# Both attention score products on all rows of the array, with zeros in the spare rows

## The edit

KROWS stays 72, ROWS goes, and TOP = 126 comes. The tiles q_rows and k_rows get 128 rows; the two extra rows (negated maxima, ones) move from rows 72 and 73 to rows 126 and 127. Rows 72 to 125 hold zeros: rows 64 to 127 of all four tiles are cleared once at the start, the first pair by VectorE, the second by GpSimd, and SP waits for both before the DMAs of the ones. The first product reads rows 0 to 125 instead of 0 to 71; the second reads all 128 instead of 74, by the size of the tiles, with no edit of its line.

```diff
-ROWS = KROWS + 2
+TOP = P - 2
...
-        QA = [sb(f"q_rows{i}", [ROWS, CPB, G, CH], BF16) for i in range(2)]
-        KA = [sb(f"k_rows{i}", [ROWS, G, S], BF16) for i in range(2)]
+        QA = [sb(f"q_rows{i}", [P, CPB, G, CH], BF16) for i in range(2)]
+        KA = [sb(f"k_rows{i}", [P, G, S], BF16) for i in range(2)]
...
+        s_spare = [sem(f"spare_rows{i}_cleared") for i in range(2)]
...
+        def clear_spare(memset, i):
+            memset(KA[i][BD:P, :, :].rearrange("p g t -> p (g t)").bitcast(F32), 0.0).then_inc(s_spare[i], 1)
+            memset(QA[i][BD:P, :, :, :].rearrange("p c g t -> p (c g t)").bitcast(F32), 0.0).then_inc(s_spare[i], 1)
...
-                                          QA[g.par][0:KROWS, qb // HQ, j, qb % HQ * P:(qb % HQ + 1) * P],
-                                          KA[g.par][0:KROWS, j, k0 + k:k0 + k + w], start=(at + k) % 512 == 0,
+                                          QA[g.par][0:TOP, qb // HQ, j, qb % HQ * P:(qb % HQ + 1) * P],
+                                          KA[g.par][0:TOP, j, k0 + k:k0 + k + w], start=(at + k) % 512 == 0,
...
+            clear_spare(v.memset, 0)
             in_turn(D_RING, core(), side())
...
             sp.wait_ge(s_ident, 2)
             for i in range(2):
+                sp.wait_ge(s_spare[i], 2)
+            for i in range(2):
                 for j in range(G):
                     for h in range(2):
-                        sp.dma_start(KA[i][KROWS:ROWS, j, h * CH:(h + 1) * CH], k_ones[:, :]).then_inc(s_ones, 16)
+                        sp.dma_start(KA[i][TOP:P, j, h * CH:(h + 1) * CH], k_ones[:, :]).then_inc(s_ones, 16)
...
-                sp.dma_start(QA[g.par][KROWS:ROWS, half, :, :].rearrange("r j (q t) -> r (j q) t", t=P),
+                sp.dma_start(QA[g.par][TOP:P, half, :, :].rearrange("r j (q t) -> r (j q) t", t=P),
                              nrow[half][:, :]).then_inc(s_rows[half], 16)
...
             link(g_.memset(nmax2[:, :, :, :, :].rearrange("p a b c d -> p (a b c d)"), 0.0))
+            clear_spare(g_.memset, 1)
+            pool.wait_ge(s_spare[1], 2)
             root("a0", nscale[:, tiles_of(0)], spread[:, tiles_of(0)])
```

## The computation

```python
scores = einsum('bhnqd,bhnkd->bhnqk', qb, kb) * scale      # first block: distance 1 to 128
scores = where(allowed, scores, NEG)
attn = softmax(scores, axis=-1)
...
a = einsum('bhqd,bhkd->bhqk', q, k) * hd ** (-0.5)          # second and fourth block: causal
a = softmax(where(mask, -1000000000.0, a), axis=-1)
out = einsum('bhqk,bhkd->bhqd', a, v)
```

## Where the time went without the edit

| | |
|---|---|
| median of 2 runs | 1140.98 us (1136.52 to 1145.44) |
| the profiled execution's own time | 1145.77 us |
| its span, first to last instruction | 1144.0 us |
| TensorE busy | 961.5 us, 84% of the span |
| VectorE busy | 689.8 us, 60% |
| ScalarE busy | 502.2 us, 44% |
| GpSimd busy | 271.2 us, 24% |
| mean granted TensorE clock | 0.847 of full speed |

### Profiler output for the unedited kernel

The page is one execution under the profiler, slowest core; times in us unless marked ns, Lnnn a source line. Parts: engine busy times, 40 slices in busy tenths (PEclk is TensorE's granted clock), DMA queues, the critical chain, the costliest instruction groups (busy, mean ns, idle before and its releaser), DMA issues.

```text
span 1144.0 us, 16288 instructions
## 1 busy us (share of the span) xinstructions
PE 961.5 (84%) x6297; PEld 460.3 (40%) x6297; DVE 689.8 (60%) x1199; ACT 502.2 (44%) x936; POOL 271.2 (24%) x414
## 2 busy tenths in 40 slices
PE   5684988786898899998899878887998788899957
PEld 2352554443342333343344423434344234353335
DVE  6582554756567667766456646754676387457433
ACT  4242234334234457654234563433455545247731
POOL 5155324464220401112002140120023111001120
PEclk9887678979566789997789987979899799689997
DMA  4413221113200003100001031000000401001000
GB/s 122 93 50 95 70 69 43 43 43 98 60 21 22 21 23 116 43 23 21 21 1 30 14 96 42 23 21 22 22 22 1 116 22 43 1 22 43 19 1 19
DMA packets 54748, 47.92 MB, mean 42 GB/s; under 512 B 7624, under 2 KB 54416, under 8 KB 54544
## 3 DMA queue, kind: packets, MB, share of 16 engines
q1 hardware_dynamic: 52816, 46.33, 14.7%
q10 hardware_dynamic: 1856, 0.55, 0.2%
HBM read 32.81 MB, written 13.63 MB: 41 GB/s over the span
## 4 chain that ended last, share of the span: by engine, by line
PE 62%; DVE 20%; ACT 4%; issue 4%; DMA 4%; SPq 2%; POOL 2%; ACTq 1%; POOLq 0%; DVEq 0%
PE max_bank L471 14%; PE pv_bank L521 14%; PE score_bank L497 10%; DVE neg_max L1140 10%; PE max_bank L478 4%; PE max_bank L741 4%; PE max_bank L757 3%; DMA k_rows<-qk_parts 2%; PE max_bank L554 2%; ACT probs L926 2%; SPq L1497 2%; PE score_bank L533 2%; PE score_bank L562 2%; DVE pv_t L1371 1%; PE max_bank L695 1%
## 5 line engine op out<-in xcount | busy, mean ns | idle before, releaser
L1140 DVE TENSOR_REDUCE neg_max<-max_bank 128x4 f32<-128x1024 f32 (+7 forms) x416 | 426.0, 1046 | 270.0 <-PE max_bank L478 267.9
L926 ACT ACTIVATE probs<-score_bank 128x512 f32<-128x512 f32 (+1 forms) x728 | 396.9, 581 | 435.9 <-PE score_bank L497 379.2
L1554 POOL TENSOR_SCALAR_AFFINE_SELECT probs<-probs 128x512 f32<-128x512 f32 (+2 forms) x304 | 172.4, 587 | 730.7 <-ACT probs L926 729.9
L471 PE MATMUL max_bank<-k_rows,q_rows 72*128 72x256 bf16 (+3 forms) x1024 | 255.8, 354 | 74.7 <-DVE neg_max L1140 28.5
L497 PE MATMUL score_bank<-q_rows,k_rows 74*128 74x512 bf16 (+3 forms) x1056 | 271.1, 340 | 9.2 <-DMA q_rows<-neg_max_rows 3.5
L521 PE MATMUL pv_bank<-probs,v_all 128*9 128x512 f32 (+3 forms) x2112 | 230.0, 512 | 35.9 <-POOL probs L1554 19.1
L471 PEld LDWEIGHTS max_bank<-k_rows,q_rows 72*128 72x128 bf16 x1024 | 81.7, 105 | 268.4 <-issue 104.6
L497 PEld LDWEIGHTS score_bank<-q_rows,k_rows 74*128 74x128 bf16 x1056 | 100.9, 109 | 99.9 <-ACT probs L926 32.9
L478 PE MATMUL max_bank<-causal_n,ident_b 128*128 128x128 bf16 (+1 forms) x448 | 96.1, 252 | 0.0
L521 PEld LDWEIGHTS pv_bank<-probs,v_all 128*9 128x9 f32 x2112 | 31.9, 89 | 120.2 <-issue 64.5
L478 PEld LDWEIGHTS max_bank<-causal_n,ident_b 128*128 128x128 bf16 x448 | 48.6, 110 | 54.6 <-issue 20.1
(11 more groups left out here) (206 smaller groups left out, 756.5 us busy)
## 6 DMA issues: line engine op xcount, KB each, us to landing
q_rows<-qk_parts SPq DMA_DIRECT2D x144, 96.0 KB
k_rows<-qk_parts SPq DMA_DIRECT2D x144, 96.0 KB
qk_parts<-qk_split SPq DMA_DIRECT2D x24, 384.0 KB, 3.3
qk_parts<-qk_split SPq DMA_DIRECT2D x12, 256.0 KB, 3.8
b_qkv_w<-L_attn_b_w_qkv SPq DMA_DIRECT2D x1, 1536.0 KB, 7.6
x<-L_attn_a_x SPq DMA_DIRECT2D x2, 512.0 KB, 5.4
out<-x SPq DMA_DIRECT2D x2, 512.0 KB, 3.2
q_rows<-neg_max_rows SPq DMA_DIRECT2D x48, 8.0 KB
```

The costliest lines, as they stand in the source:

```text
L471: mm = nc.tensor.matmul(bank[:, at + k:at + k + w], QA[g.par][0:KROWS, qb // HQ, j, qb % HQ * P:(qb % HQ + 1) * P], KA[g.par][0:KROWS, j, ...
L926: nc.scalar.activation(PR[:, at:at + nh, 0:nq], bank[:, 0:nh * nq].rearrange("p (h q) -> p h q", h=nh), ACT.Exp, scale=HSCALE).then_inc(A_ ...
L1140: v.tensor_reduce(nmax[:, heads[0]:heads[0] + nh, qb], src[:, :, 0:nk], AX.X, ALU.max, negate=True).then_inc(D_RING.empty, 1)
L1554: return g_.affine_select(out=ap, in_=ap, compare_op=ALU.is_ge, fill=fill, base=base, pattern=pattern, channel_multiplier=cm)
```

## Measured

The edit saved 5.2% of the run time.

The changed kernel takes 1076.56 us (median of 11 runs, 1069.73 to 1081.25), the kernel before 1137.03 us (10 runs). The ratio is 0.948, 95% interval 0.944 to 0.952: 5.2% faster, 60 us. The profiled execution took 1069.73 us with a span of 1068.0 us. It is the fastest of the 11, and the profiled one of before, 1145.77 us, was slower than each of the 10, so the two profiles lie 76 us apart, more than the medians do. Over all runs recorded with their clock, here and beside the experiments, the mean clock was 0.846 to 0.877 before and 0.922 to 0.932 after.

The account below looks back on a forecast made before the run. TensorE was taken as the bound, slowed by about 350 us at half clock. From the profiled 1145.8 us, minus 72 for the clock, plus 0 and 0, gave 1074, or 1069 us on the median scale; range 1036 to 1120 us.

Parts of the forecast that it names:

- What bounds the kernel, and the pattern in the slow stretches: TensorE, busy 84% of the span, about 350 us at half clock; fully busy on 32, 72 or 74 rows stays slow.
- Full rows as enough: Clock pattern: a TensorE fully busy on 128 rows is raised to full clock.
- The argument on zeros: Mask products hold a mostly zero identity matrix, yet pieces with more of them rise, so spare zero rows should count.
- (1) Matmuls: 2080 score matmuls get more rows, same columns: between 0 and 10 ns each, taken as 0, 21 us at the far end.
- (2) and (3) Clearing and wait: Start of kernel: memsets on VectorE and GpSimd and SP's later DMAs of the ones stay hidden; cost 0, bounds 0 and 5 us.
- (4) The clock: 180 us of half-clock time turns (130 in long stretches, 50 of the other 165) at 0.40 each, gaining 72 us.
- eleven stretches: Eleven of the longest half-clock stretches with TensorE work, 54 to 10 us, 185.5 us together; some 5 us of each would stay.
- Price per microsecond of slow clock: Time given back per turned slow microsecond: 0.33 from two windowed-attention groups, 0.45 from TensorE's busy share; 0.40 taken.
- A (rows don't count): Rival: clock follows something other than rows, or only rows with data; time stays 1141 us, at most 1146; chance 0.12.
- B (the clock rises, the time doesn't follow): Rival: only 100 us turn at 0.33 or less as TensorE waits more; 33 us gained, 1108 us; chance 0.14.
- C (the side work loses the clock): Rival: float32 side matmuls, less covered, fall to half speed; about 1165 us; chance 0.04.
- The signs named ahead: Changed profile: clock about 0.92, long slow stretches gone or cut, TensorE busy 70 to 100 us less, memsets before 8 us.

Follow-up runs that it names:

- Experiments 1 to 6: Changed kernel with fewer product rows: 72, 74 rows 1.001; second product alone 0.958; first alone 0.962; 94, 96 rows 0.963; 98, 100 rows 0.957; 82, 84 rows 0.985.
- experiment 7: Changed kernel with ones instead of zeros in the keys' spare rows, the queries' still zeros: 1077.92 us, ratio 0.951 to the kernel before.
- experiment 1: Changed kernel with tiles, clearing and wait kept, but products reading 72 and 74 rows as before: 1137.69 us, ratio 1.001 to the kernel before.
- experiments 2 to 6: Changed kernel with only the second product wide (0.958), only the first (0.962), or both on 94, 96 (0.963), 98, 100 (0.957), 82, 84 rows (0.985).

## Review

### Why the prediction was right, and by how much its terms were off

**What bounds the kernel, and the pattern in the slow stretches: right where the forecast needed it.** Reading that fully busy stretches stay slow when narrow products fill them was the step that carried the forecast. Experiments 1 to 6 show it directly: with the start held, rows alone move the clock.

**Full rows as enough: wrong.** The prediction put the pattern as "one that is fully busy on 128 rows is raised". The piece from 769.50 above is a counterexample, and the trace of before held one too. From 759.70 to 763.00 TensorE was busy all along on 16 products of L554, with 128 rows and 8 columns each, and the clock stayed at 0.50 until about 766.5 (L554 alone):

```profile
759.70:763.00 3.30, 3.30 (x16) 3.30 (x16) 0.50 0.00 0
```

**The argument on zeros: misread.** The prediction said that the pieces that rise have more mask products, whose identity matrix is mostly zeros. They have fewer: L478 is in flight for 2.38 us in the pieces of the earlier trace rows and for 4.03 us in those of the earlier trace rows. Only the value products are more, 13.20 against 7.40 us, and these don't hold an identity matrix. So the rows gave no support for counting rows of zeros, which the prediction itself called inferred. That part of the forecast came true by luck; the change itself and experiment 7 are what shows it.

**(1) Matmuls, taken at 0, bound 10 ns each: 0.** 383 against 384 ns at equal clock. So the 10 ns between the forms of the earlier trace rows were not the rows' own, as was assumed.

**(2) and (3) Clearing and wait, taken at 0: 0.** The memsets took 1.76 and 1.80 us where 1.9 and 2.05 were estimated; the ones were issued from 6.56 where 7.0 was; experiment 1 gives 1.001.

**(4) The clock: mechanism right, size a little high for the medians.** Turned time between the two profiles is 350 - 145 = 205 us, against 180; the price is 76 / 205 = 0.37, against 0.40. The two errors nearly cancel: 72 us were forecast and 76 measured from profile to profile. Of the eleven stretches 55 us were expected to stay and 56.5 did, but that is luck in part: not 5 us stayed in each, but nothing in four of them, and two pieces of 13.4 and 13.5 us are nearly half of what did. The 165 us of other slow time gave about 205 - 129 = 76 us, not 50. So the term mis-sized is the falls that no longer happen and the short stretches: it was a third by choice and came out near a half. Against the medians the forecast was 7.5 us low (1069 and 1076.56): the term measured on the medians is 60 us and not 72 (it was sized on the profile of a slow execution, with 350 us at half clock), and the median before turned out 4 us lower than the one it started from. The ends of the spread, worked out again, are 1035 and 1101 us and not 1036 and 1100, which changes nothing.

**Price per microsecond of slow clock.** A second value comes from experiment 1 and the repeated changed kernel: spans 1136.7 and 1071.4 us, slow time 1136.7 x 0.152 x 2 = 346 and 1071.4 x 0.075 x 2 = 161 us, so 65.3 / 185 = 0.35. Both lie between the two ends taken from rows, 0.33 and 0.45. That it isn't 0.5 is put down here to waits for other engines, of which VectorE's share of the chain, 24% after 20%, is a sign; no run separates this.

**The rivals.** A (rows don't count) fell with experiments 2 to 6, and its form "only rows with data count" with the zeros in them; in experiment 7 ones did no more than zeros. The Trainium skill's statement in "TensorE: Matmul & The Clock Gate", Part 1 on the HAM clock gate, that the ratio follows how busy the engine has been, holds for the idle falls (the piece from 271.1, TensorE working 8.07 of 13.50 us). For the others the measurement decides against reading "busy" as time in flight: from 281.00 to 334.00 experiment 1 had matmuls in flight for 47.10 us and stayed at 0.50, and the changed kernel, with them in flight for 42.90 us of the same stretch, had a mean of 0.87. B (the clock rises, the time doesn't follow) came near in its price, 0.33 against the 0.35 to 0.37 measured, but not in the turned time, 100 us against some 185 to 205. C (the side work loses the clock) didn't happen: the matmuls of the feed-forward's first layer gained too, from 45.4 to 33.7 us busy, with 42.2 in experiment 1 and 40.3 with 84 rows. That the wider score products beside them are the reason fits these numbers. Before and after:

```profile
L741 PE MATMUL max_bank<-normed_t,f_up_t 128*128 128x512 f32 x64 | 45.4, 853 | 4.9 <-DVE pv_t L1371 4.7
```

```profile
L748 PE MATMUL max_bank<-normed_t,f_up_t 128*128 128x512 f32 x64 | 33.7, 656 | 7.6 <-DVE pv_t L1378 6.3
```

**The signs named ahead.** TensorE's busy time down by 70 to 100 us (88), VectorE's the same, the memsets before 8 us, the store within 1 us (0.84 us earlier) came as said. So did the score products: at 512 columns their means fell from 428 to 394 ns and from 412 to 386, and the shortest of all stayed at 216 and 217. The mean clock was to be about 0.92 and was 0.922 to 0.932 over the runs. "Gone or cut to a few microseconds" was too strong: the stretch of 54 us left two of 13.5 and 3.2 us, the one of 20 us left 6.6 us, and only the two of 13.5 us went.

**What stays open.** What besides rows and busy time counts, as in the pieces with one and with eight columns. The runs also don't separate the rows of the weights from those of the moving operand, as a matmul has as many of one as of the other.

### What to carry to other kernels

Before tuning a kernel that TensorE bounds, ask the trace for stretches at half clock in which TensorE is busy from end to end, and look at how many rows their matmuls use. Where they use few, filling the spare rows with zeros is free at equal clock (383 and 384 ns here) and a clearing at the start, under the wait for the first input, pays for it once; the gain is not in proportion to the rows, so try a few counts or go straight to all. Full rows don't settle it by themselves, as the piece from 769.50 shows. Judge it by several executions or several places, since one stretch at half clock can differ between kernels with the same products there (0.50 and 0.87 from 134.90). Size it by slow time that turns times a price between what a like pair of stretches shows and half of TensorE's busy share (0.33 to 0.45 here, 0.35 to 0.37 measured, in this one kernel).

### What the runs showed of the hardware that was not expected

- The effect levels off: the second product alone gives 0.958, the first alone 0.962, both 0.948; of the 5.2%, 96 rows give 3.7 and 84 rows 1.5.
- It isn't in strips of 32 rows: 74, 84 and 96 rows, all within three strips, give clocks of 0.848, 0.882 and 0.918 in the profiled executions.
- Float32 matmuls seem to show it as bfloat16 ones do: around the latent products ten traces with 32 rows have mean clocks of 0.50 to 0.89, the one with 128 rows has 1.00.
- Full rows and a fully busy TensorE don't hold the clock by themselves: it fell during products of 128 rows and one column (L797, about 769.3 us).
